# Edge softmax: one outer product on VectorE, contracted over 128 rows on TensorE

### Which function is being tuned?

```python
w_m = (efeat @ W_msg + b_msg).reshape(E, in_f, -1)     # in_f = 16, out = 16
w_a = (efeat @ W_attn + b_attn).reshape(E, in_f, -1)
h_src = feat[src][:, :, None]
e1 = w_m * h_src
e2 = w_a * h_src
seg_max = jax.ops.segment_max(e2, dst, num_segments=N)
ex = jnp.exp(e2 - seg_max[dst])
denom = jax.ops.segment_sum(ex, dst, num_segments=N)
attn = ex / denom[dst]
ft = jax.ops.segment_sum(e1 * attn, dst, num_segments=N)
return ft.sum(axis=1)
```

### What was edited?

The edge features are loaded eight times over, so that they fill 128 partitions, and VectorE multiplies them with the spread row, once for a tile (`outer`, 128 x 1024). TensorE then contracts its 128 rows with the weights (repeated for each of the eight inputs of a half, and zero elsewhere), for both kinds of scores. The biases are no longer a row of ones: three more bf16 matmuls, of the three bf16 parts of a bias matrix with the three-part source row, are accumulated on each of the four results. `e2` and `e1` so stand in PSUM complete. ScalarE's copy of the spread row goes away; its reciprocal (`inv`) is written to PSUM in the spread row's place. Some work is issued a step earlier, and the bias parts are made once ahead of the loop. The diff, cut to its core:

```diff
-        xT = sb("xT", [PARTS * F, ET], BF16)
         halves = [u.rearrange("p (h e) -> p h e", h=CH) for u in unit]
-        hS, ww, lnd, inv = halves[0:4]
-        e1, rat = halves[4:6], halves[6:8]
+        _, ww, lnd, _ = halves[0:4]
+        outer, rat = [unit[0], unit[4]], halves[6:8]
+        bias_raw = arena[0:PARTS * F, 13 * UNIT:13 * UNIT + 2 * CH * P]
+        bias_rest = [unit[5][0:PARTS * F, k * 512:(k + 1) * 512] for k in range(2)]
...
+        xT = [t[0:PARTS * F, 0:ET // 2].bitcast(BF16) for t in ain]
+        wl, bias_high = yout[0][:, 0:2 * CH * P], yout[1][0:PARTS * F, 0:CH * P].bitcast(BF16)
...
+        inv = ps[2][:, :].rearrange("p (h e) -> p h e", h=CH)
...
-            sp.dma_start(wl[:, :], wlog).then_inc(cst_in, 16)
+            for j in range(PACK):
+                sp.dma_start(wl[j * F:(j + 1) * F, :], wlog[0:F, :]).then_inc(cst_in, 16)
+            sp.dma_start(bias_raw, wlog[F:F + 1, :].broadcast_to((PARTS * F, 2 * CH * P))).then_inc(cst_in, 16)
...
-                    sp.dma_start(eft[b][:, :], ef[:, bass.ds((2 * i + c) * ET, ET)]).then_inc(main_in[b], 16)
+                    sp.dma_start(eft[b], ef[0:F, bass.ds((2 * i + c) * ET, ET)]
+                                 .unsqueeze(0).broadcast_to((PACK, F, ET))).then_inc(main_in[b], 16)
...
-                    act.wait_ge(h_ps, n + 1)
-                    if later(i, c, 1):
-                        act.wait_ge(e1_done, n)
-                    act.activation(flat(hS), ps[2][:, :], ACT.Copy).then_inc(h_sb, 1)
...
+                if inside(i, c - 2, TILES):
+                    act.wait_ge(ln_done, 2 * i + c - 2 + 1)
+                    if later(i, c - 2, 1):
+                        act.wait_ge(rat_done, 2 * i + c - 2)
+                    act.wait_ge(outer_done, 2 * i + c + 2 if inside(i, c + 1, TILES) else TILES)
+                    act.activation(inv, lnd[:, :, :], ACT.Exp, scale=-1.0).then_inc(inv_done, 1)
+                if c % 2:
+                    cast_x(i, c + 3)
+                copy_xT(i, c + 2)
...
+                replicate(i, c + 1)
+                transpose(i, c + 2)
+                scores(i, c + 1)
                 if inside(i, c, TILES):
-                    pe.wait_ge(xT_sb, n + 1)
                     if later(i, c, 1):
-                        pe.wait_ge(h_sb, n)
-                    for h in range(CH):
-                        last = pe.matmul(ps[2][:, h * ET:(h + 1) * ET], repsel[:, h * P:(h + 1) * P], xT[:, :],
-                                         start=True, stop=True)
-                    last.then_inc(h_ps, 1)
-                    pe.wait_ge(main_in[b], 32 * (nth(i, c) + 1))
-                    for k, used, made in ((0, w_done, wa_ps), (1, e1_done, wm_ps)):
-                        if later(i, c, 1):
-                            pe.wait_ge(used, n)
-                        elif k == 0:
-                            pe.wait_ge(w_made, TYPES)
-                        else:
-                            pe.wait_ge(slots_done, 3)
-                        for h in range(CH):
-                            last = pe.matmul(ps[k][:, h * ET:(h + 1) * ET],
-                                             wl[:, (k * CH + h) * P:(k * CH + h + 1) * P], eft[b][:, :],
-                                             start=True, stop=True)
-                        last.then_inc(made, 1)
-                transpose(i, c + 1)
+                        pe.wait_ge(q_done, n)
+                    else:
+                        pe.wait_ge(slots_done, 3)
+                    products(1, b).then_inc(e1_ps, 1)
+
+            def products(k, b):
+
+                for h in range(CH):
+                    o = ps[k][:, h * ET:(h + 1) * ET]
+                    cols = slice((k * CH + h) * P, (k * CH + h + 1) * P)
+                    pe.matmul(o, wl[:, cols], outer[b][:, h * ET:(h + 1) * ET], start=True, stop=False)
+                    pe.matmul(o, bias_high[:, cols], xT[b][:, :], start=False, stop=False)
+                    for r in range(2):
+                        last = pe.matmul(o, high(bias_rest[r])[:, cols], xT[b][:, :], start=False, stop=r == 1)
+                return last
+
+            def replicate(i, c):
+
+                if not inside(i, c, TILES):
+                    return
+                n = 2 * i + c
+                pe.wait_ge(xT_sb, n + 1)
+                if later(i, c, 1):
+                    pe.wait_ge(outer_done, n)
+                if later(i, c, 4):
+                    pe.wait_ge(rat_done, n - 3)
+                for h in range(CH):
+                    last = pe.matmul(ps[2][:, h * ET:(h + 1) * ET], repsel[:, h * P:(h + 1) * P], xT[c % 2][:, :],
+                                     start=True, stop=True)
+                last.then_inc(h_ps, 1)
+
+            def scores(i, c):
+
+                if not inside(i, c, TILES):
+                    return
+                n = 2 * i + c
+                pe.wait_ge(outer_done, n + 1)
+                if later(i, c, 1):
+                    pe.wait_ge(w_done, n)
+                else:
+                    pe.wait_ge(w_made, TYPES)
+                    pe.wait_ge(bias_w, 5)
+                products(0, c % 2).then_inc(e2_ps, 1)
...
+            by_kind = lambda t: t.rearrange("p (k c) -> p k c", k=2)
+            dve.tensor_tensor(by_kind(bias_raw), by_kind(bias_raw),
+                              repf.unsqueeze(1).broadcast_to((PARTS * F, 2, CH * P)), ALU.mult).then_inc(bias_w, 1)
+            dve.wait_ge(bias_w, 1)
+            dve.tensor_copy(bias_high[:, :], bias_raw).then_inc(bias_w, 1)
+            dve.wait_ge(bias_w, 2)
+            dve.tensor_tensor(bias_rest[0], bias_raw, bias_high[:, :], ALU.subtract).then_inc(bias_w, 1)
+            dve.wait_ge(bias_w, 3)
+            dve.tensor_tensor(bias_rest[1], bias_rest[0], high(bias_rest[0]), ALU.subtract).then_inc(bias_w, 1)
+            by_row = wl[:, :].rearrange("p (a j f) -> p a j f", a=2 * CH, j=PACK)
+            dve.tensor_tensor(by_row, by_row, cst[:, C_BLK:C_BLK + PACK].unsqueeze(1).unsqueeze(3)
+                              .broadcast_to((P, 2 * CH, PACK, F)), ALU.mult).then_inc(bias_w, 1)
...
-                e2p = ps[0][:, :].rearrange("p (h e) -> p h e", h=CH)
-                if c % 2:
-                    split(i, c + 1)
+                e2p, e1p = (ps[k][:, :].rearrange("p (h e) -> p h e", h=CH) for k in range(2))
+                if c % 2 == 0:
+                    split(i, c + 2)
                 if inside(i, c, TILES):
 
-                    dve.wait_ge(h_sb, n + 1)
-                    dve.wait_ge(wa_ps, n + 1)
-                    dve.tensor_tensor(ps[0][:, :], ps[0][:, :], flat(hS), ALU.mult).then_inc(e2_done, 1)
+                    dve.wait_ge(e2_ps, n + 1)
...
-                    dve.wait_ge(wm_ps, n + 1)
-                    dve.tensor_tensor(flat(e1[b]), ps[1][:, :], flat(hS), ALU.mult).then_inc(e1_done, 1)
+                make_outer(i, c + 1)
                 if inside(i, c - 1, TILES):
 
                     m = n - 1
@@ -1579,7 +1624,8 @@
                     dve.wait_ge(p_done, m + 1)
                     if later(i, c - 1, 1):
                         dve.wait_ge(num_done, m)
-                    dve.scalar_tensor_tensor(body(qq), body(uu[o]), 1.0, e1[o], ALU.mult, ALU.mult).then_inc(q_done, 1)
+                    dve.wait_ge(e1_ps, m + 1)
+                    dve.scalar_tensor_tensor(body(qq), body(uu[o]), 1.0, e1p, ALU.mult, ALU.mult).then_inc(q_done, 1)
...
+            def make_outer(i, c):
+
+                if not inside(i, c, TILES):
+                    return
+                b = c % 2
+                n = 2 * i + c
+                dve.wait_ge(h_ps, n + 1)
+                dve.wait_ge(main_in[b], 32 * (nth(i, c) + 1))
+                if later(i, c, 2):
+                    dve.wait_ge(e1_ps, n - 1)
+                dve.tensor_tensor(outer[b].rearrange("p (h e) -> p h e", h=CH),
+                                  ps[2][:, :].rearrange("p (h e) -> p h e", h=CH),
+                                  eft[b].unsqueeze(1).broadcast_to((P, CH, ET)), ALU.mult).then_inc(outer_done, 1)
+
+            make_outer(0, 0)
```

More of the change, by code:

```diff
@@ L130, in build_program @@
         zero = sb("zero", [P, W])
-        wl = sb("wl", [F + 1, 2 * CH * P])
         UNIT, N_UNITS, N_ACC = 1024, 20, -(-(BLOCKS + 1) * P // 1024)
@@ L174, in build_program @@
         edge_in = sb("edge_in", [P, 4 * ET])
-        eft = [edge_in[0:F + 1, b * ET:(b + 1) * ET] for b in range(2)]
+        eft = [edge_in[:, b * ET:(b + 1) * ET] for b in range(2)]
         far = [edge_in[:, (2 + b) * ET:(3 + b) * ET] for b in range(2)]
@@ L275, in build_program @@
         fidx_made, xidx_made, x_gathered = sem("fidx_made"), sem("xidx_made"), sem("x_gathered")
-        xT_ps, xT_sb, h_ps, h_sb, wa_ps, wm_ps = (sem(n) for n in ("xT_ps", "xT_sb", "h_ps", "h_sb", "wa_ps", "wm_ps"))
-        e2_done, m_first, m_done, e1_done, w_done, r_done, p_first, q_first = (
```

(31 more changed lines are left out.)

### What does the profiler show before the change?

The page is one execution under the profiler, slowest core; times in us unless marked ns, Lnnn a source line. Parts: engine busy times, 40 slices in busy tenths (PEclk is TensorE's granted clock), DMA queues, the critical chain, the costliest instruction groups (busy, mean ns, idle before and its releaser), DMA issues. The chain is left out here.

```text
span 4844.0 us, 55642 instructions
## 1 busy us (share of the span) xinstructions
PE 3219.3 (66%) x12357; PEld 2400.8 (50%) x12357; DVE 3456.9 (71%) x5645; ACT 1660.7 (34%) x4307; POOL 3269.5 (67%) x2803
## 2 busy tenths in 40 slices
PE   7999999999824444434999344463444637777786
PEld 3444454444424444334888233453344437777532
DVE  7999999999976555555888455654566865555588
ACT  4666666666522111101555111130111332222144
POOL 4777777777646888887999777717777247777100
PEclk9999999999976555656999556675556655555798
DMA  4111111111043333343332000040000320000022
GB/s 108 46 48 42 45 42 48 45 42 45 25 118 77 58 58 59 58 70 71 80 89 63 17 7 7 7 116 7 7 7 7 90 72 7 7 7 7 8 72 65
DMA packets 399122, 224.56 MB, mean 46 GB/s; under 512 B 106219, under 2 KB 369199, under 8 KB 398979
## 3 DMA queue, kind: packets, MB, share of 16 engines
q1 hardware_dynamic: 279698, 203.40, 14.9%
q0 software_dynamic: 119296, 19.68, 6.2%
HBM read 158.12 MB, written 64.76 MB: 46 GB/s over the span
## 5 line engine op out<-in xcount | busy, mean ns | idle before, releaser
L1291 PE MATMUL ps<-arena 128*128 128x128 f32 x2976 | 663.4, 412 | 620.9 <-DVE arena L1803 565.7
L755 POOL DMA_INDIRECT extra<-x_t,srci x784 | 779.7, 995 | 260.5 <-issue 244.7
L1291 PEld LDWEIGHTS ps<-arena 128*128 128x128 f32 x2976 | 615.8, 315 | 658.0 <-issue 647.6
L1195 PE MATMUL ps<-edge_in,wl 17*128 17x512 f32 x784 | 701.9, 1072 | 19.5 <-DVE arena L1572 15.5
L739 POOL DMA_INDIRECT sums<-cmb,sidx x392 | 612.9, 1564 | 142.9 <-issue 113.7
L701 POOL DMA_INDIRECT xg<-in_x,xidx x392 | 480.3, 1225 | 213.4 <-issue 116.0
L688 POOL DMA_INDIRECT ft_t<-fts,fidx x392 | 507.5, 1295 | 143.3 <-issue 120.0
L1803 DVE TENSOR_TENSOR arena<-jmask,ps 128x1024 f32<-128x1024 f32 (+1 forms) x174 | 212.4, 1221 | 505.6 <-ACT ps L1001 497.5
L1820 DVE TENSOR_TENSOR arena<-arena,ps 128x128 f32 x1488 | 426.2, 286 | 186.1 <-DVE arena L1820 32.8
L1234 PE MATMUL ps<-arena 128*128 128x128 f32 x992 | 225.7, 419 | 450.9 <-DVE arena L1653 354.3
L755 POOL DMA_INDIRECT extra<-h_t,srci x392 | 370.0, 944 | 215.4 <-issue 209.9
(11 more groups left out here) (230 smaller groups left out, 5975.5 us busy)
## 6 DMA issues: line engine op xcount, KB each, us to landing
edge_in<-far_row SPq DMA_DIRECT2D x98, 256.0 KB
ain<-in_src_row SPq DMA_DIRECT2D x56, 448.0 KB, 3.9
sums<-zero SPq DMA_DIRECT2D x132, 144.0 KB, 3.0
arena<-rel_t SPq DMA_DIRECT2D x63, 256.0 KB, 4.2
x_t<-yout SPq DMA_DIRECT2D x28, 448.0 KB, 3.4
xin<-x_t SPq DMA_DIRECT2D x28, 448.0 KB, 4.4
extra<-x_t,srci POOLq DMA_INDIRECT x784, 2.3
ain<-x_t SPq DMA_DIRECT2D x28, 448.0 KB, 5.4
```

The lines of the kernel that those rows point to most:

```text
L755: pool.indirect_dma_start(dy[:, t, :], None, table, bass.IndirectOffsetOnAxis(ap=srci[:, t:t + 1], axis=0)).then_inc(d_gathered[n % QUEUE] ...
L1195: last = pe.matmul(ps[k][:, h * ET:(h + 1) * ET], wl[:, (k * CH + h) * P:(k * CH + h + 1) * P], eft[b][:, :], start=True, stop=True)
L1291: last = pe.matmul(slot_sums(k, n)[:, j * P:(j + 1) * P], oneh[b][:, j * P:(j + 1) * P], placed[b][:, j * P:(j + 1) * P], start=True, stop ...
```

### How fast was the old version?

| | us |
|---|---|
| kernel before, median of 3 | 4845.99 (4842.31 to 4846.11) |
| the profiled execution's own time | 4845.83 |
| its span in the trace | 4844.0 |
| TensorE matmul busy | 3219.3 (66%) |
| VectorE busy | 3456.9 (71%) |
| ScalarE busy | 1660.7 (34%) |
| GpSimd busy | 3269.5 (67%) |

### Faster or slower?

The edit cost 13.2% of the run time.

The changed kernel took 5483.79 us (median; 5479.69 to 5486.57), against 4845.47 us for the kernel before measured beside it: the ratio is 1.1319, with a 95% interval from 1.1306 to 1.1331. It is 638 us slower.

The account below looks back on a forecast made before the run. TensorE, nearly full in the softmax loop, was to bound it: 6.8 + 4.95 + 3.55 + 1.03 plus a 1.4 us round trip gives 17.7 us against 13.04, at most +457 us over 98 steps; predicted 5290 us, range 5070 to 5360.

Parts of the forecast that it names:

- Replication and the trip through VectorE: Softmax loop, each step: row replication 1.03 us on TensorE, then scores wait about 1.4 us for VectorE's product of the same tile.
- the weighted sum: Softmax loop, TensorE: its 16 fp32 instructions were to take 3.55 us of each step.
- TensorE's scores: Softmax loop, each step: eight fp32 instructions at 0.85 us, 6.8 us, plus twelve bf16 bias matmuls, 4.95 us, weight loads hidden.
- The middle way: Softmax loop, TensorE: successive bf16 matmuls cost 0.21 us each, not 0.41; step 15.3 us, time 5070 us; no separate chance.
- The strongest way to the other side: Softmax loop: TensorE's added matmuls vanish in its waiting, VectorE sets a 12 us step; 4750 us; chance of faster 0.05.

### Why was the prediction wrong?

**The direction and its ground were right.** The prediction said that TensorE was nearly full before (984 of 1,050 us busy, VectorE 1,027), that twelve more bf16 matmuls a step cannot hide there, and that the product saved on VectorE brings nothing then. The main cause of the outcome is just this: the twelve bf16 matmuls that add the biases. The step grew from 13.12 to 19.57 us (from start to start, over more than 80 steps of each trace; the 13.04 of the prediction came from a count in 600 us), and 98 times the difference is 632 of the 638 us. With these matmuls left out the changed kernel takes 4755 us instead of 5484, 1.5% less than the kernel before (by the ratios the twelve cost 714 us). VectorE then sets the step, at 12.24 us.

**The matmuls' prices were nearly right at the pace of that stretch.** The forecast priced an fp32 instruction of 512 columns at 0.85 us, which is seen again, and a bf16 one at 0.41, where a steady sequence shows 0.43. It had taken the 0.41 from the lengths of two overlapping rows and not from their starts. Replication and the trip through VectorE were put at 2.43 us (1.03 + 1.4, the 1.4 an estimate), and measured 2.43; the weighted sum at 3.55, and measured 3.53.

**The term that was mis-sized is TensorE's scores:** 6.8 + 4.95 = 11.75 us a step, measured 13.57. The step that failed is this sum, with its assumption that the weight loads of the added matmuls hide under the work before them. The forecast took rows of uniform sequences (eight fp32 instructions over 17 rows, two bf16 matmuls over 48) and added them as if kinds could be mixed at no cost. In the changed kernel TensorE goes four times a step from a matmul over 128 rows to one over 48 and back, and the next weights are then not loaded ahead. The late load is itself only 0.10 us long, so it is a sign of the cost and not the whole of it. Each of these rounds costs 0.4 us: one fp32 pair and three bf16 matmuls take 3.39 us, and with the fp32 matmuls cut down to 48 rows too they take 2.98. So 4 x 0.4 = 1.6 of the missing 1.82 us a step is the change of height, some 160 us of the time, and the other 0.2 us is the bf16 price of 0.43 instead of 0.41. The kernel with 48 rows throughout the scores took 5336 us; it gains 130 us and not 160, because a start after a wait and a change to the 128 rows of the weighted sum remain. That the type changes between fp32 and bf16 was the first explanation, and that kernel refuted it, as it still alternates the types. The Trainium skill, TensorEngine Tiling, section Key Properties, says that changing the tiling mode drains the engine, which would fit; that 48 rows count as another mode than 128 is a reading of that page, and no run here shows the drain itself.

The kernel before already had such a place. Its timeline of one step:

```profile
609.25 7.16 PE L1195 MATMUL ps<-edge_in,wl 17*128 17x512 f32 x8
...
616.34 0.37 PEld L1210 LDWEIGHTS ps<-identb,xq 128*48 128x48 bf16 x4 [1.50 <-issue]
```

Eight fp32 instructions over 17 rows take 7.09 us until the transposes over 128 rows start, 0.29 us more than 8 x 0.85, and the weights of the transposes are loaded only then. That this is the same cost wasn't tested.

**The middle way misread what the pace hangs on.** The forecast allowed that bf16 matmuls cost 0.21 us, and gave 5070 us for it. That price exists, but it is the clock's: at a granted clock of 1.00, in kernels whose clock row moves, they start 0.22 us apart, at 0.50 it is 0.40 to 0.43. The kernel before and the changed one show a granted clock of 1.00 over the whole softmax loop, and fp32 instructions 0.85 us apart; in kernels whose clock row moves, 0.85 us belongs to 0.50, and at 1.00 four instructions take 1.91 us. So the row of 1.00 isn't the clock of these matmuls, which ran as at 1.2 GHz. The Trainium skill, TensorE: Matmul & The Clock Gate, Part 1, gives 426.7 ns for 512 columns at 1.2 GHz and 215.7 ns at 2.4, which the 0.43 and 0.22 here match. It also warns there that clock events in a trace have been seen to be unreliable, and this case's trace agrees: 1.00 stands beside fp32 instructions 0.85 us apart.

**The strongest way to the other side did not happen.** It said that TensorE's pace in these rows is not its own but that of the loop it waits in, and that the added matmuls vanish. They did not. What is true in it is that the pace isn't fixed: with the fp32 matmuls of both halves put ahead of the bf16 ones, the same matmuls took 5216 us instead of 5484. Some 76 us of that are changes of height saved (0.39 us twice a step, 98 steps), and most of the rest is the clock, which rises in a part of each step. With ScalarE's copy of the source rows moved out of the way as well, the kernel took 4919 us, which is still 1.7% slower than the kernel before.

**ScalarE's wait was not in the forecast, and cost nothing there.** A copy on ScalarE waits for the numerator scores and holds up the hand-over of the running maximum. That way, from the end of one step's scores to the start of the next, takes 6.04 us over ScalarE and VectorE, as long as TensorE's own, 5.96. Moving the copy alone brought 0.2%, which the intervals don't tell from nothing. Once TensorE was faster the same move brought 304 us (5216 to 4919 us, taken by the ratios to the kernel before, 1.0801 and 1.0173). TensorE's mean wait ahead of the scores fell from about 2.3 to 0.9 us a step, which is some 130 us; the rest came with the clock, whose mean in the loop went from 0.60 to 0.70.

**Left open:** why the clock rises in part of a step in some orders of the same matmuls and never, for 1,900 us, in the changed kernel. TensorE's busy share over the loop doesn't tell them apart: it is 94% in the kernel before, which keeps the slow pace, and 94% in the fastest order of the changed kernel. Open too is why the weights of another height are not loaded ahead, and what makes up the 0.4 us.

### What carries over to other kernels?

Before moving work from one engine to another, add up the second engine step by step, not from its share over the whole kernel: VectorE's 1.2 us was bought here with some 6.5 us of TensorE. Price a sequence of matmuls from a sequence of the same mixture, from start to start; where heights or kinds alternate, look in the weight-load rows whether the next load still comes ahead, and group matmuls of one height. And check the granted clock against the pace of a matmul of known size before taking it as a fact.

### What was not expected of the hardware?

- Going from a matmul over 128 rows to one over 48 and back cost 0.4 us (3.39 against 2.98 us for one fp32 pair and three bf16 matmuls), though the number of columns was the same; changing between fp32 and bf16 at equal rows cost nothing.
- A granted clock of 1.00 in the trace stood over stretches of 1,300 and 1,900 us in which 512-column fp32 instructions started 0.85 us apart, the pace that other orders of the same matmuls show at 0.50.
- Reordering the four fp32 and twelve bf16 score matmuls of a step, with no work left out, moved TensorE from the slow pace all the time to double pace in a part of each step.
